# Gated cross-attention and soft mixture of experts: split products in a new order, a rearranged front, a last tile closed in column halves

**Trace summary.** One profiled execution on the slowest core, in us unless ns is written; L12 is line 12 of the kernel. 1 busy time (PEld: TensorE's weight loads), 2 busy tenths in 40 slices (PEclk: granted clock), 3 DMA queues, 4 the chain that ended last, 5 costly groups with the idle time before them and its releaser, 6 DMA issues.

```text
span 182.5 us, 2586 instructions; the slowest of 8 cores (181.1 to 182.5 us)
## 1 busy us (share of the span) xinstructions
PE 172.4 (94%) x826; PEld 135.5 (74%) x826; DVE 116.2 (64%) x270; ACT 110.6 (61%) x244; POOL 96.1 (53%) x106
## 2 busy tenths in 40 slices
PE   2899989899999999999999999999999999999992
PEld 2157443657888878888898888888888888897781
DVE  1988978798775181354859665545742837899713
ACT  3577789898974295743694942877631336764310
POOL 2345358699874937970089200804495043546570
PEclk9999999999999999999999999999999999999999
DMA  5999999400024089502700394010223302312213
GB/s 145 263 241 252 310 310 320 139 0 4 2 61 169 4 251 260 178 0 54 233 4 2 92 290 198 0 57 0 57 61 97 76 0 61 106 24 102 58 57 115
DMA packets 6302, 21.22 MB, mean 116 GB/s; under 512 B 738, under 2 KB 738, under 8 KB 4754
## 3 DMA queue, kind: packets, MB, share of 16 engines
q1 hardware_dynamic: 6288, 21.07, 39.1%
q10 hardware_dynamic: 2, 0.00, 0.0%
HBM read 20.55 MB, written 0.52 MB: 115 GB/s over the span
## 4 chain that ended last, share of the span: by engine, by line
PE 74%; DMA 10%; ACT 6%; DVE 4%; SPq 3%; issue 2%; DVEq 0%; ACTq 0%
PE bank_logits L1184 26%; PE bank_slots L1184 12%; PE bank_acc L1184 10%; DMA wts_raw<-w 10%; PE bank_turn L1184 6%; PE bank_z L1184 6%; PE bank_slots L1340 4%; PE bank_turn L1325 4%; PE bank_logits L1258 2%; DVE h_raw L996 2%; PE bank_slots L1341 2%; ACT x_row L513 1%; ACT wts_hi L585 1%; SPq L321 1%; PE bank_turn L1219 1%
## 5 line engine op out<-in xcount | busy, mean ns | idle before, releaser
L284 POOL TENSOR_TENSOR wts_lo<-wts_raw,wts_hi 128x512 fp32r<-128x512 f32 x16 | 20.7, 1307 | 27.8 <-ACT wts_hi L585 27.8
L1184 PE MATMUL bank_logits<-uT_hi,wts_hi 128*128 128x512 f32 x56 | 22.7, 406 | 0.0
L279 POOL TENSOR_TENSOR wts_lo<-wts_raw,wts_hi 128x512 fp32r<-128x512 f32 x16 | 20.2, 1289 | 3.7 <-ACT wts_hi L585 2.3
L1184 PE MATMUL bank_logits<-uT_hi,wts_lo 128*128 128x512 f32 x56 | 21.9, 392 | 0.0
L1184 PE MATMUL bank_logits<-uT_lo,wts_hi 128*128 128x512 f32 x56 | 21.8, 390 | 0.0
L409 POOL TENSOR_TENSOR w_lo<-w_raw,w_hi 128x512 fp32r<-128x512 f32 x16 | 21.0, 1311 | 1.3
L407 POOL TENSOR_SCALAR w_hi<-w_raw 128x512 fp32r<-128x512 f32 x16 | 9.9, 620 | 22.0 <-PE bank_acc L1184 21.7
L585 ACT ACTIVATE wts_hi<-wts_raw 128x512 fp32r<-128x512 f32 x32 | 19.1, 622 | 3.1 <-DMA wts_raw<-mu 2.6
L619 ACT ACTIVATE eT<-l_scaled,shift,logit_scale 128x512 f32<-128x512 f32 x16 | 13.0, 810 | 12.3 <-DVE wts_lo L961 7.3
L626 ACT ACTIVATE e_hi<-bank_turn 128x512 fp32r<-128x512 f32 x16 | 9.5, 594 | 12.6 <-PE bank_turn L1325 9.6
L1340 PE MATMUL bank_slots<-y_parts,e_hi 128*128 128x256 f32 x64 | 15.9, 331 | 0.1
(11 more groups left out here) (229 smaller groups left out, 452.5 us busy)
## 6 DMA issues: line engine op xcount, KB each, us to landing
wts_raw<-w SPq DMA_DIRECT2D x4, 1024.0 KB, 12.5
wts_raw<-mu SPq DMA_DIRECT2D x4, 1024.0 KB, 9.2
w_raw<-w SPq DMA_DIRECT2D x16, 256.0 KB, 2.7
mu_rows<-mu_by_slot SPq DMA_DIRECT2D x4, 1024.0 KB, 9.6
mu_rows<-ctx_w SPq DMA_DIRECT2D x4, 256.0 KB, 4.3
b_bc<-b SPq DMA_DIRECT2D x4, 256.0 KB, 14.1
x_own<-x SPq DMA_DIRECT2D x2, 256.0 KB, 6.6
gam_bet<-gains SPq DMA_DIRECT2D x1, 512.0 KB, 12.0
```

Source lines behind the costliest of these rows:

```text
L279: eng.tensor_tensor(wts_lo[:, place, cols], wts_raw[:, place, cols], wts_hi[:, place, cols].bitcast(F32), ALU.subtract).then_inc(w1_lo_don ...
L284: eng.tensor_tensor(wts_lo[:, place, cols], wts_raw[:, place, cols], wts_hi[:, place, cols].bitcast(F32), ALU.subtract).then_inc(mu_lo_don ...
L1184: ins = nc.tensor.matmul(dst, a, c, start=start and n == 0, stop=stop and n == len(passes) - 1, skip_group_check=not check)
```

**Old kernel.**

| quantity | value |
|---|---|
| time, median of 3 runs | 184.56 us (184.47 to 185.18) |
| the profiled execution's own time | 184.44 us |
| span of its slowest core (all cores 181.1 to 182.5) | 182.5 us |
| TensorE (PE) busy | 172.4 us, 94% |
| VectorE (DVE) busy | 116.2 us, 64% |
| ScalarE (ACT) busy | 110.6 us, 61% |
| GpSimd (POOL) busy | 96.1 us, 53% |
| share of the chain that ended last: PE, DMA, ACT, DVE | 74%, 10%, 6%, 4% |
| granted TensorE clock of the cores | 0.977 to 1.000 |

**Computes.**

```python
# per sequence: x [512, 512], ctx [512, 512], 16 experts with 128 slots each, hidden width 128
xq = quant_dequant_act_1x128(layernorm(x))        # fp8 rounding, one scale for each token and 128 columns
wq = quant_dequant_weight_128x128(ctx)            # fp8 rounding, one scale for each 128x128 block
x = x + tanh(g_xattn) * einsum('emk,enk->emn', xq, wq)
v = layernorm(x); x_ln = layernorm(v) * gamma + beta
logits = einsum('bnd,des->bnes', l2norm(x_ln) * scale, l2norm(mu))
dispatch = softmax(logits, axis=1)                # over the tokens
combine = softmax(logits.reshape(B, N, E * S))    # over all slots
slot_in = einsum('bnd,bnes->besd', x_ln, dispatch)
h = gelu(einsum('besd,edh->besh', slot_in, W1) + b1)
slot_out = einsum('besh,ehd->besd', h, W2) + b2
out = x + tanh(g_ffn) * einsum('bsd,bns->bnd', slot_out, combine)
```

**Patch.**

- Front. The fourth weight piece is scaled back by GpSimd in two column halves and no longer by VectorE in one operation; the third signals its two halves separately, and the first product waits for halves. The reduction for the second pair of weight scales comes ahead of the rounding of the first token tile, and ScalarE makes its diagonal. `add_x(0)` stands where a warm-up product stood, a warm-up product is halved, another one is dropped. ScalarE makes high parts of W1 later than before (the first piece) or earlier (the second group).
- Split products. Products of tokens, projections of the first three groups, `slots`, `combine` and `expand` begin with the passes that need the high parts of the operand made last; the wait for its low part stands ahead of the rest of the passes. The number of passes is the same.
- Lengths. Four transposes of a broadcast column replace VectorE's diagonal and one fp32 product with ones; they come two projections later.
- Last tile. The last two experts' share of the second token tile goes, in column halves, into two other banks; VectorE adds the accumulator into x ahead of that, and the second tile is finished and stored in two halves.
- Queues. The lists of all four engines are put in another order from the front to the end.

```diff
+        LAST_HALVES = [bank["slots0"][:, HALVES[0]], bank["slots1"][:, HALVES[1]]]
...
+        WT_PARTS = (1, 1, 2, 2)
+
         def w_dequant(engine, eng, k):
             engine.wait_ge(q_rounded[k], 1)
-            rounded = bound_bank(k) if k == KD - 1 else row(k)
-            eng.tensor_tensor(by_block(wT[:, k, :]), by_block(rounded), spread(dequant[:, k, :]), ALU.mult).then_inc(wT_done[k], 1)
+            eng.tensor_tensor(by_block(wT[:, k, :]), by_block(row(k)), spread(dequant[:, k, :]), ALU.mult).then_inc(wT_done[k], 1)
+
+        def w_dequant_last(engine, eng):
+            k = KD - 1
+            engine.wait_ge(q_rounded[k], 1)
+            for half, cols in enumerate(HALVES):
+                blocks = slice(2 * half, 2 * half + 2)
+                scales = dequant[:, k, blocks].rearrange("p (k a) -> p k a", a=1).to_broadcast([P, 2, P])
+                eng.tensor_tensor(by_block(wT[:, k, cols]), by_block(row(k)[:, cols]), scales, ALU.mult).then_inc(wT_done[k], 1)
...
-            for t in range(OT):
-                sp.wait_ge(out_ready, t + 1)
-                sp.dma_start(out[t * P:(t + 1) * P, :], x_own[:, t, :]).then_inc(out_written[t], 16)
-            for t in range(OT):
-                sp.wait_ge(out_written[t], 16)
+            sp.wait_ge(out_ready, 1)
+            sp.dma_start(out[0:P, :], x_own[:, 0, :]).then_inc(out_written[0], 16)
+            for half, cols in enumerate(HALVES):
+                sp.wait_ge(out_ready, half + 2)
+                sp.dma_start(out[P:2 * P, cols], x_own[:, 1, cols]).then_inc(out_written[half + 1], 16)
+            for n in range(OT + 1):
+                sp.wait_ge(out_written[n], 16)
...
             w_dequant(pool, nc.gpsimd, 1)
+            w_dequant_last(pool, nc.gpsimd)
             root(0, 1, x_var_done, x_rstd_done)
             root(1, 0, var_done, rstd_done)
             low_wT(0)
+            root(0, 2, x_var_done, x_rstd_done)
             low_wT(1)
-            root(0, 2, x_var_done, x_rstd_done)
...
+            def second_block_diag():
+                act.wait_ge(block_max_done, 2)
+                act.wait_ge(consts_done, 2)
+                nc.scalar.activation(block_diag[:, 1, :], ident[0:2 * KD, 0:2 * KD], ACT.Copy, scale=block_amax[:, 1:2]).then_inc(block_diag_done, 1)
+
+            def scale_blocks(n, blocks=tuple(range(KD))):
                 if n < NT:
                     act.wait_ge(w_scale_done, n // 2 + 1)
                 else:
                     act.wait_ge(x_quant_done, n - NT + 1)
-                for kb in range(KD):
+                for kb in blocks:
                     a = row(n)[:, kb * P:(kb + 1) * P]
                     ins = nc.scalar.activation(a, a, ACT.Copy, scale=quant[:, n, kb:kb + 1])
-                ins.then_inc(q_scaled[n], 1)
+                if blocks[-1] == KD - 1:
+                    ins.then_inc(q_scaled[n], 1)
 
...
                     cols = slice(nb * P, (nb + 1) * P)
                     ins = nc.scalar.activation(wT[:, k, cols], row(k)[:, cols], ACT.Copy, scale=dequant[:, k, nb:nb + 1])
-                ins.then_inc(wT_done[k], 1)
+                    if nb % 2 == 1:
+                        ins.then_inc(wT_done[k], 1)
...
             centre_x(0)
             scale_blocks(NT)
             bound(NT)
-            scale_blocks(0)
+            scale_blocks(0, (0, 1))
+            second_block_diag()
+            scale_blocks(0, (2, 3))
             bound(0)
             bound(1)
             scale_blocks(2)
             bound(2)
             keep_x(0)
             bound(3)
-            high_w1(0, 0)
             dequant_w(2)
             high_wT(0)
             high_wT(1)
             centre_x(1)
+            high_w1(0, 0)
+            high_w1(1, 0)
+            high_w1(1, 1)
             high_wT(2)
             high_wT(3)
+            keep_first_u()
             keep_first_own()
-            keep_first_u()
-            high_w1(2, 0)
             scale_blocks(NT + 1)
             bound(NT + 1)
             centre_x(2)
-            high_w1(1, 0)
-            high_w1(1, 1)
+            high_w1(0, 1)
+            high_w1(0, 2)
             dequant_x(1)
             scale_blocks(NT + 2)
             keep_x(1)
             bound(NT + 2)
...
-                dve.wait_ge(consts_done, 2)
-                nc.vector.tensor_scalar(block_diag[:, half, :], ident[0:2 * KD, 0:2 * KD], block_amax[:, half:half + 1], None, ALU.mult).then_inc(block_diag_done, 1)
+                if half == 0:
+                    dve.wait_ge(block_max_done, 1)
+                    dve.wait_ge(consts_done, 2)
+                    nc.vector.tensor_scalar(block_diag[:, 0, :], ident[0:2 * KD, 0:2 * KD], block_amax[:, 0:1], None, ALU.mult).then_inc(block_diag_done, 1)
 
...
 
             def round_last(n):
-                rounded = bound_bank(n) if n == KD - 1 else row(n)
-                nc.vector.scalar_tensor_tensor(rounded, bound_bank(n), BOUND_LEAST, row(n), ALU.max, ALU.subtract).then_inc(q_rounded[n], 1)
+                nc.vector.scalar_tensor_tensor(row(n), bound_bank(n), BOUND_LEAST, row(n), ALU.max, ALU.subtract).then_inc(q_rounded[n], 1)
...
-            def diagonal():
-
-                dve.wait_ge(inverse_done, NT)
-                nc.vector.tensor_tensor(inv_bc[:, :, :], ident[:, :].rearrange("p (a c) -> p a c", a=1).to_broadcast([P, NT, P]),
-                                        inv_length[:, :].rearrange("p (t a) -> p t a", a=1).to_broadcast([P, NT, P]), ALU.mult).then_inc(diagonal_done, 1)
 
...
+            def begin_second():
+
+                dve.wait_ge(sum_done, 1)
+                nc.vector.scalar_tensor_tensor(x_own[:, 1, :], acc[1][:, :], z_inv[:, 1:2], x_own[:, 1, :], ALU.mult, ALU.add).then_inc(second_begun, 1)
+
+            def finish_first():
+                dve.wait_ge(sum_done, 2)
+                nc.vector.scalar_tensor_tensor(x_own[:, 0, :], acc[0][:, :], z_inv[:, 0:1], x_own[:, 0, :], ALU.mult, ALU.add).then_inc(out_ready, 1)
+
+            def finish_second(half):
+                cols = HALVES[half]
+                dve.wait_ge(second_begun, 1)
+                dve.wait_ge(sum_done, half + 3)
+                nc.vector.scalar_tensor_tensor(x_own[:, 1, cols], LAST_HALVES[half], z_inv[:, 1:2], x_own[:, 1, cols], ALU.mult, ALU.add).then_inc(out_ready, 1)
+
             dve.wait_ge(tanh_done, 3)
...
             w_block_max(0)
             w_amax(3)
             w_scale(0)
+            w_block_max(1)
             round_first(NT)
-            w_block_max(1)
             round_last(NT)
             w_scale(1)
             round_first(0)
...
             round_last(2)
             round_first(3)
             round_last(3)
-            w_dequant(dve, nc.vector, 3)
             x_stats(1)
             gated_stats(0)
             centre_first()
...
...
...
             low_z(13)
             low_z(14)
             low_z(15)
-            dve.wait_ge(sum_done, 0 + 1)
-            nc.vector.scalar_tensor_tensor(x_own[:, 0, :], acc[0][:, :], z_inv[:, 0:0 + 1], x_own[:, 0, :], ALU.mult, ALU.add).then_inc(out_ready, 1)
-            dve.wait_ge(sum_done, 1 + 1)
-            nc.vector.scalar_tensor_tensor(x_own[:, 1, :], acc[1][:, :], z_inv[:, 1:1 + 1], x_own[:, 1, :], ALU.mult, ALU.add).then_inc(out_ready, 1)
+            begin_second()
+            finish_first()
+            finish_second(0)
+            finish_second(1)
 
...
+            def high_rows(dst, terms, start=True, check=True):
+
+                passes = [(a_hi, b) for a_hi, _, b_hi, b_lo in terms for b in (b_hi, b_lo)]
+                for n, (a, c) in enumerate(passes):
+                    nc.tensor.matmul(dst, a, c, start=start and n == 0, stop=False, skip_group_check=not check)
+
+            def low_rows(dst, terms, stop=True, check=True):
+
+                for n, (_, a_lo, b_hi, _) in enumerate(terms):
+                    ins = nc.tensor.matmul(dst, a_lo, b_hi, start=False, stop=stop and n == len(terms) - 1, skip_group_check=not check)
                 return ins
...
-            def add_x():
+            def add_x(half):
 
                 pe.wait_ge(x_in[0], 16)
-                for half, cols in enumerate(HALVES):
-                    if half == 1:
-                        pe.wait_ge(q_rounded[NT], 1)
-                    nc.tensor.matmul(FIRST_X1[half], ident[:, :], x_tile(0)[:, cols], start=True, stop=False)
+                if half == 1:
+                    pe.wait_ge(q_rounded[NT], 1)
+                nc.tensor.matmul(FIRST_X1[half], ident[:, :], x_tile(0)[:, HALVES[half]], start=True, stop=False)
 
...
             def product_first():
 
                 pe.wait_ge(x_kept, 1)
                 for k in range(KD):
-                    pe.wait_ge(wT_done[k], 1)
                     for half, cols in enumerate(HALVES):
+                        if half < WT_PARTS[k]:
+                            pe.wait_ge(wT_done[k], half + 1)
```

(181 more changed lines are left out.)

236 lines of the change are left out of this document (111 added, 125 removed).

**Outcome.** The kernel now needs 1.3% less time.

| | before | changed |
|---|---|---|
| time, median | 184.56 us | 182.21 us (three executions, 182.06 to 182.88) |
| ratio to before, 95% interval | | 0.9874 [0.9844, 0.9904] |
| span of a core, median | 181.95 us | 179.80 us |

The change made the kernel 1.3% faster, about 2.3 us; 182.3 us had been forecast. In some executions several cores show a lower granted clock and take some 20 us longer (cores 0, 1, 6 and 7 in the profiled execution of the changed kernel, at 0.840 to 0.849), and all times, medians and rows here are of executions and cores without it. Rows of the changed kernel are of its core 4 (span 179.6 us), beside core 4 of the kernel before (182.0 us), which differs little from the core of the earlier trace rows.

A forecast was written before the change was run, and what follows sets the result against it. TensorE was taken to bound the kernel from the first projections to the last accumulation, busy 172.4 of 182.5 us. Terms 0.8 + 0.6 + 0.4 + 0.3 + 0.3 + 0.2 - 0.3 = 2.3 us gave 182.3 us, range 180.7 to 184.2.

The forecast's parts named there:

- The front: Before the first projection: moving the W1 copy, fourth weight piece to GpSimd in halves, and a dropped warm-up together save 0.8 us.
- The second token tile's product: Its high passes run during VectorE's subtraction of 0.70 us instead of waiting for it, saving 0.6 us.
- The lengths: Spreading the lengths: four transposes replace an fp32 product of 0.86 us in two passes and need about half, saving 0.4 us.
- The tail: At the end: covering a 0.45 us wait for a low part saves 0.3 us; halving the final VectorE operation saves 0.3 us.
- The middle: Other small waits there give 0.2 us; new waits in the reordered lists cost 0.3 us.
- The strongest way to the other side: Late second W1 load holds ScalarE's turned copies; first projection about 2 us later, time 185.6 us; slower given 0.08.

**Why the prediction was right, and where its steps were not.**

**The cause of the outcome.** The kernel became 2.3 us faster (ratio 0.9874 [0.9844, 0.9904]) through four gains, none of which is the whole. The new front is the largest by times: put alone on the kernel before, it took the time from 185.09 to 183.91 us. Next, the second token tile's product starts on its high operand while VectorE makes the low part: the stretch from the first projection to it is 7.46 us, and 8.19 in each variant that waits for the low part. The end in column halves is worth 0.54 us from the last pass to the end (3.36 us with the tile closed whole, 2.82 with halves), and the spreading of the lengths about 0.44 where it stands. Some 0.4 us was given back in the tail.

**What bounds the kernel.** The prediction took TensorE to be the bound from the first projections on, so that a lead of the front would reach the end. That held: with the front alone on the kernel before, every later stretch stayed as it was (for instance 80.09 us from the first `slots` to the turning of the masses in both), and the median span of a core fell by 1.15 us, as the time did by 1.2.

**The front: size near, cause wrong.** The prediction took 0.8 us off for three things: a W1 copy moved behind the third weight piece, the fourth piece scaled by GpSimd in halves, and a dropped warm-up product. The new front gave 1.2 us where it was put alone (0.7 to 2.4 by its interval); in the changed kernel the first projection began 0.7 us earlier (22.98 against 23.69, medians of the cores). But with the first two undone, the kernel took 182.07 us, no more than with them (ratio to before 0.9869, against 0.9874 with them). The fourth piece was not on the path before either. VectorE was done with it at 19.29, and TensorE took it up at 19.83 right behind the third piece, without a wait (core 6 of the kernel before):

```profile
19.40 0.59 PE L1236 MATMUL bank_acc<-wT,xT 128*128 128x256 f32 x2
...
19.83 0.59 PE L1236 MATMUL bank_slots<-wT,xT 128*128 128x256 f32 x2
```

The W1 copy did stand ahead of the third piece there, from 17.03 to 17.65 with the piece rounded by 16.71, but only because ScalarE had stood still 1.28 us for the turned tile. In the new front the copy fits into a gap of ScalarE that ends with VectorE's rounding, so it costs nothing in either place; whether moving it alone would have helped the kernel before was not run. The step that failed was to read two operations next to a wait as its cause. What counts is TensorE's own list. With its old fillers back, the first projection came 0.44 us later and the time was 182.85 us, against 182.07 on the same chip with the other two undone. The fillers held the spreading of the second pair of scales (VectorE waited 0.46 to 0.63 us on three cores), the turning of the first tile (the rounding of the fourth piece waited 0.20 to 0.50 us on three cores) and on two cores the first product itself (on one from 16.16, when its turned operand was copied, to 17.02). The dropped filler, the third of the things named, is one of them; it was not tested by itself, nor were the earlier block maximum and ScalarE's diagonal.

How much the front gives depends on the core. In the kernel before, the eight passes that turn the first tile took 1.11 and 1.14 us on cores 0 and 1, and 1.83 to 1.91 on the others. On these two the first projection began at 22.78 and 22.58, as early as in the changed kernel, and on the others at 23.08 to 24.53. The time is that of the slowest core, so the late ones count.

**The second token tile's product: right.** The prediction took off 0.6 us because the product no longer waits for VectorE's subtraction; 0.73 was measured, as the low part put ahead again costs that.

**The lengths: right where they stand.** 0.4 us was forecast for four transposes in place of one fp32 product. Before, the fp32 product and the projection behind it took 3.63 us from the first pass (65.78 to 69.41 on core 4), now the four transposes and the logits behind them 3.19 (69.22 to 72.41): 0.44 us less. This was read from the traces, not run alone, and it is not shown to reach the end in every order: the kernel with the old lists has the transposes too, and from the second tile's product to the first `slots` it needs 54.38 us, as the kernel before with 54.36.

**The tail: one step right, one wrong.** The last VectorE operation was forecast to save 0.3 us by taking half the columns; the end saved 0.54: the operation is 0.27 us shorter, and what it stores is halved too (128 KB landed 1.9 us from issue, 256 KB before 2.0). A wait of 0.45 us for a low part ahead of an accumulation was forecast to be covered, for 0.3 us. It was not: TensorE waits 0.41 us in the same place for a high part, because ScalarE's list now has the GELU's high part ahead of it. With the lists behind the front in their old order that wait is gone. From the turning of the masses to the last pass the changed kernel needs 12.33 us against 11.97. Of these 0.36 us, 0.09 go to the passes of half width (12.24 with the tile closed whole) and 0.26 to the new order (12.07 with the old lists). And 12.07 less the 0.09 is 11.98, so even where the wait was covered nothing of the 0.3 us was left; what took its place is left open.

**The middle.** A net loss of 0.1 us was allowed for. Between the first `slots` and the turning of the masses the two kernels need the same, 80.17 and 80.09 us. The reordered lists of the middle are no gain over the old ones with the same functions (ratio 0.9900 [0.9868, 0.9933] with the old lists), but they depend on the early start: with all waits on low parts put ahead again, the reordered kernel took 186.27 us, more than the 185.09 us of the kernel before on that chip.

**The strongest way to the other side** was that ScalarE would stand still for the second W1 load ahead of the first tile's turned copy, for about 2 us. In the changed kernel it waited 0.48 and 0.25 us for it on two of four cores, and TensorE lost nothing. In other kernels with this front it does cost. Core 4 of the one with the old lists behind it, ScalarE and then TensorE:

```profile
21.27 1.15 ACT L605 ACTIVATE wts_hi<-wts_raw 128x512 fp32r<-128x512 f32 x2 [1.66 <-DMA wts_raw<-w]
...
22.33 1.14 ACT L569 ACTIVATE y_parts<-wT 128x512 fp32r<-128x512 f32 x2
...
23.36 0.36 ACT L589 ACTIVATE uT_first<-bank_turn 128x256 f32<-128x256 f32 x1
...
23.87 1.10 PE L1302 MATMUL bank_logits<-wts_raw,uT_first 128*128 128x512 f32 x2 [1.30 <-ACT uT_first L589]
```

The load was there at 21.27, not at 24.5 as the third had been, so the first projection lost 1.1 us (TensorE waited 1.30 in place of 0.17) and not 2. On two more cores of this kernel it lost 0.4 and 0.5 us, and with the front alone on the kernel before 0.2 to 0.4 us on four of six cores. The Trainium skill, page "PSUM — Partial Sum Buffer", section "Engine vs sequencer instructions", says that ScalarE's queue is strictly first in, first out; the trace agrees, as the turned tile was ready by 22.57 and its copy began at 23.36, behind two weight copies that the load had held.

**The total** came out within 0.1 us partly by luck. Set beside the stretches, the tail's wait was off by 0.66 us (0.3 to be saved, 0.36 lost) and the front by 0.1; the second product gave 0.28 us more than forecast (0.88 for the stretch, as some cores waited longer before) and the end 0.26 more.

**What to carry to other kernels.**

Before a wait is put down to the operation next to it, ask which engine's result would end it if that operation were gone; here two such moves were worth nothing, while fillers in TensorE's list had held back short steps (the spreading of the scales, the turning of a tile) that two other engines waited for. Starting a split product on its high operand is worth the time of the subtraction (0.73 us) where nothing else covers it. It also changes which orders of work are good, so an order laid out for it must not be judged, or kept, without it (spans of 183.6 against 179.8 us). And where a number varies from core to core by more than the effect, as the first projection's start does here, one core of each kernel shows nothing; medians or a run beside it do.

**What the runs showed of the hardware beyond this.**

Passes of 256 columns cost little against passes of 512: the last tile's twelve half-width passes took 1.44 us from first to last (12 x 0.12), where six full ones take 1.36 (6 x 0.227). The Trainium skill, page "TensorE: Matmul & The Clock Gate", section "Back-to-back issue gap", puts an isolated gap at 262 cycles for 256 columns and 518 for 512, by estimate 0.11 and 0.22 us at 2.4 GHz; the trace is 5 to 10% above. For a sustained stream of weight load and matmul the same section gives 131 ns at 512 columns; these passes are such a stream and took 227 ns, so here the measurement decides.

The granted clock in the front varied from core to core. Core 4 of the changed kernel, stretches of 2 us (length; busy time of PE, PEld, DVE, ACT, POOL; granted clock, DMA share, GB/s):

```profile
10.00:12.00 2.00, 1.48 (x6) 1.04 (x5) 1.78 (x5) 1.97 (x7) 1.07 (x2) 0.76 0.88 280
12.00:14.00 2.00, 2.00 (x11) 1.91 (x10) 1.92 (x3) 1.97 (x7) 1.43 (x2) 0.50 0.36 132
14.00:16.00 2.00, 1.86 (x8) 0.99 (x7) 1.93 (x4) 1.37 (x3) 1.62 (x2) 0.88 0.97 281
```

From 12 to 14 us it is 0.50, the 1.2 GHz level, behind a stretch in which TensorE was busy for 1.48 of 2 us; in the kernel before core 4 shows 1.00 from 10 to 16 us. Yet the eight turning passes of the first tile took 1.91 us in both. With TensorE's old front list the same passes took 1.05 us on core 4, at a granted 1.00 behind a stretch of 0.57. So in the first 16 us the granted clock in the records does not tell a pass's length, and why is left open.
